# Sixteen-batch mixer: value rows made once, gate mixing without negated weights, next tokens normalised on ScalarE

## The chip, the cores and the metric

One core of a Trainium2 chip runs the whole program in one launch. The metric is the device time of that launch in microseconds; three runs of the kernel before gave 1888.82, 1890.0 and 1893.94 us, so the time before is 1890.0 us (median).

## The reference

Sixteen batches of 512 tokens with 256 features go through one adaptive layer-norm block: first a mixer (windowed attention beside a state-space scan), then a dense MLP, then a top-2 mixture of eight experts. Only the mixer is touched by the change. Cut to that part:

```python
h  = layernorm(x) * (1 + ca) + sa              # per-batch scale and shift
xn = layernorm(h) * ln1_g + ln1_b
q, k, v = split(xn @ W_qkv)                    # 16 heads of 16
# windows of 64 queries see the 64 keys before the window and their own 64, banded
attn = softmax(q @ k_window / 4, masked) @ v_window @ W_O + b_O
g = sigmoid(xn @ W_g + b_g)
states[t] = A * states[t-1] + drive[t];   y = states @ C_w
h1 = h + g * attn + (1 - g) * y                # then the MLP half of the block
```

## The kernel before

The mixer works on one batch at a time in a loop (`body(b, last)` on each engine, from line 755 on TensorE, 835 on ScalarE, 967 on VectorE, 1103 on GpSimd, 537 on the SyncE DMA queue). The program is written by hand with semaphores; each engine runs its list in order, and a wait stops everything behind it on that engine.

A batch has 8 windows. TensorE first makes queries (2 groups of 6 products of 512 columns) and drive (6), then value rows. A window n needs the values of 128 tokens: 64 before it and its own 64. So the kernel computes value rows for eight overlapping groups of 128 tokens (`value_rows(u)`, u = 0 to 3, each 2 windows x 6 products of 256 columns), and ScalarE copies them to V (L849). Then a loop over steps s = 0 to 10: scores of window s with queries on the partitions (L668, L673), row maxima on VectorE (L987), a transpose of them (L783) and a copy to `shift` (L1011), scores of window s-1 with keys on the partitions (L687 to L699), exp on ScalarE (L856), the products with V and the denominators of window s-2 (L715, L721), reciprocal and multiplication on VectorE (L993, L997) for s-3, the high half on ScalarE (L866), the low half on GpSimd (L1116). `on` has two buffers, so L997 of window n waits for the low half of window n-2. The calls of `layer_norms` in VectorE's body fix where it does statistics of other tensors between them.

The output products of four groups of 128 tokens (`outputs(b, t)`) make in one bank att - y (products with W_O, with the negated C_w called `nc`, and the bias) beside y. With tanh of half the gate in `mix`, VectorE forms ((tanh + 1) * (att - y)) * 0.5 + y (L954, L957), and GpSimd adds the residual `hres` in L1122 to give x1. SyncE stores x1 (L571) after the fourth of these additions. In its list the next things are the four spreads of the next batch's keys into `Kz` (L543), which the first scores of the next batch wait for (`k_spread`), and the copy of h to `hres` (L548).

Beside this, the next batch is prepared: VectorE takes statistics of its x (L888) and seeds an inverse root (L91 to L95), GpSimd refines it in 12 small steps (L102 to L105), VectorE normalises x (L919, `s_norm0`), GpSimd modulates to h in two passes (L1097, L1100), VectorE takes the statistics of h at step 2, seeds at step 3, GpSimd refines 8 columns and makes two shift columns (L1088, L1090), and VectorE normalises h at step 8.

## Time and profile before

| what | value |
|---|---|
| median of three runs | 1890.0 us |
| profiled execution | 1881.76 us (its span 1880.0 us) |
| TensorE busy | 1708.9 us (91%) |
| VectorE busy | 1400.1 us (74%) |
| GpSimd busy | 1053.0 us (56%) |
| ScalarE busy | 932.8 us (50%) |
| mixer stage, from the rows of drive and of x1 | about 40 to 814 us of the span |

The span is cut in instructions with a start and a length; a wait is shown as the idle time ahead of an instruction, with the engine and line that ended it. One engine's idle time only costs something if the work that sets the end is behind it.

### The profile page before, as it was taken

To read this page: it belongs to the slowest core of one execution; us is meant where nothing else is said; L and a number is where in the kernel's file an instruction comes from. 1 tells how busy PE (TensorE), PEld (TensorE's weight loads), DVE (VectorE), ACT (ScalarE), POOL (GpSimd) and SP (SyncE) were. 2 spreads that over 40 slices of the span, in tenths; PEclk is the share of its full clock that TensorE was granted. 3 is DMA by queue.
4 is the path that set the end of the run, shared out by engine and by line. 5 is a ranking of instruction groups with operands and counts; after the bars stand their busy time and mean duration, and the time that the engine had idled before them with its cause. 6 is when DMAs were issued, how large, how long until landed. Compare 5 with 4: busy or idle time off the path is not lost. (4 is left out here: it accounts for less than half of the span.)

```text
span 1880.0 us, 65175 instructions
## 1 busy us (share of the span) xinstructions
PE 1708.9 (91%) x23024; PEld 1322.8 (70%) x23025; DVE 1400.1 (74%) x3235; ACT 932.8 (50%) x1738; POOL 1053.0 (56%) x1304
## 2 busy tenths in 40 slices
PE   4999999999999999889999999925999999999996
PEld 1777777777767777656666666614888888888886
DVE  7788888888888888548988888862666666666665
ACT  3444444444444444346665556503555555555553
POOL 5333333333333333335888888863676666666664
PEclk7999999999999999999999999967999999999999
DMA  5222222322232222235445455414776677777775
GB/s 160 86 74 75 70 71 75 76 75 76 76 76 76 76 75 59 58 105 175 152 157 155 127 141 149 147 40 93 133 134 131 129 133 134 133 130 130 130 133 72
DMA packets 244091, 201.94 MB, mean 107 GB/s; under 512 B 115524, under 2 KB 224775, under 8 KB 243776
## 3 DMA queue, kind: packets, MB, share of 16 engines
q1 hardware_dynamic: 189696, 123.93, 25.8%
q0 software_dynamic: 36352, 56.78, 16.2%
q10 hardware_dynamic: 17856, 18.37, 2.9%
q8 instruction: 162, 2.65, 0.6%
q14 instruction: 25, 0.20, 0.0%
HBM read 109.14 MB, written 62.38 MB: 91 GB/s over the span
## 5 line engine op out<-in xcount | busy, mean ns | idle before, releaser
L1970 POOL DMA_INDIRECT out<-experts_y,experts_entry x144 | 236.1, 1640 | 151.3 <-DVE experts_y L1946 113.7
L1889 ACT ACTIVATE experts_g<-experts_pg,x_b 128x256 f32<-128x256 f32 x288 | 120.7, 470 | 204.4 <-PE experts_pv L132 201.4
L856 ACT ACTIVATE mixer_prob<-mixer_sc 128x1024 f32<-128x1024 f32 x128 | 131.3, 1025 | 163.5 <-PE mixer_sc L699 163.5
L1911 DVE TENSOR_SCALAR experts_v<-experts_v 128x512 f32<-128x512 f32 x144 | 62.5, 434 | 181.8 <-ACT experts_v L1889 181.8
L130 PE MATMUL experts_pg<-experts_xT,x_w 128*128 128x256 f16 x576 | 158.0, 274 | 38.3 <-DMA experts_xT<-experts_rows 33.3
L1960 POOL DMA_INDIRECT experts_rows<-scratch_xs,experts_entry x144 | 153.2, 1064 | 68.8 <-issue 50.1
L1603 POOL DMA_INDIRECT scratch_queue<-mlp_entry,mlp_slot x128 | 150.6, 1177 | 41.6 <-issue 36.0
L987 DVE TENSOR_REDUCE w_mx<-mixer_sc 128x8 bf16<-128x1024 f32 x128 | 156.3, 1221 | 22.8 <-PE mixer_sc L673 22.8
L1116 POOL TENSOR_TENSOR mixer_oTl<-mixer_on,mixer_oTh 128x128 f16<-128x128 f32 x128 | 54.7, 433 | 187.4 <-ACT mixer_oTh L866 187.2
L130 PE MATMUL experts_py<-x_w,experts_hh 128*128 x576 | 157.1, 273 | 2.0 <-DVE experts_hl L1923 2.0
L131 PE MATMUL experts_pg<-experts_xT,x_w 128*128 128x256 f16 x576 | 157.8, 274 | 0.0
L132 PE MATMUL experts_pg<-experts_xT,x_w 128*128 128x256 f16 x576 | 157.8, 274 | 0.0
L130 PE MATMUL experts_pv<-experts_xT,x_w 128*128 128x256 f16 x576 | 157.7, 274 | 0.0
L132 PE MATMUL experts_pv<-experts_xT,x_w 128*128 128x256 f16 x576 | 157.7, 274 | 0.0
L131 PE MATMUL experts_pv<-experts_xT,x_w 128*128 128x256 f16 x576 | 157.7, 274 | 0.0
L132 PE MATMUL experts_py<-x_w,experts_hl 128*128 x576 | 157.1, 273 | 0.0
L131 PE MATMUL experts_py<-x_w,experts_hh 128*128 x576 | 157.1, 273 | 0.0
L130 PE MATMUL mlp_po<-w_w_hi,mlp_hidh 128*128 128x256 f16 x512 | 139.6, 273 | 0.2 <-DVE mlp_hidl L1558 0.2
L131 PE MATMUL mlp_po<-w_w_lo,mlp_hidh 128*128 128x256 f16 x512 | 139.7, 273 | 0.0
L132 PE MATMUL mlp_po<-w_w_hi,mlp_hidl 128*128 128x256 f16 x512 | 139.6, 273 | 0.0
L699 PE MATMUL mixer_sc<-mixer_Qh,w_Kz 64*128 64x128 f16 x2048 | 129.1, 217 | 0.4 <-issue 0.4
L1889 ACT ACTIVATE experts_v<-experts_pv,x_b 128x256 f32<-128x256 f32 x288 | 120.8, 479 | 0.0
(375 smaller groups left out, 5520.0 us busy)
## 6 DMA issues: line engine op xcount, KB each, us to landing
w_Kz<-mixer_Kt SPq DMA_DIRECT2D x64, 128.0 KB, 2.7
mixer_hres<-mixer_h SPq DMA_DIRECT2D x16, 512.0 KB, 4.4
scratch_xs<-scratch_mod SPq DMA_DIRECT2D x64, 128.0 KB, 3.5
scratch_x<-w_x SPq DMA_DIRECT2D x16, 512.0 KB, 2.9
scratch_n<-w_x SPq DMA_DIRECT2D x32, 256.0 KB, 2.3
w_nrm<-scratch_n SPq DMA_DIRECT2D x16, 512.0 KB, 5.2
mlp_stage<-in_x_w SPq DMA_DIRECT2D x16, 512.0 KB, 4.0
mlp_xb<-scratch_x SPq DMA_DIRECT2D x16, 512.0 KB
```

The costliest lines, as they stand in the source:

```text
L130: pe.matmul(out, lhs[0], rhs[0], start=start, stop=False)
L131: pe.matmul(out, lhs[0], rhs[1], start=False, stop=False)
L132: return pe.matmul(out, lhs[1], rhs[0], start=False, stop=stop)
L699: last = pe.matmul(sc[:, 2 + h, at:at + P], Kz[half_rows(h), j, i, c, keys], queries(q, h, c, n), start=False, stop=(c + j == 2 and i == 1))
L856: act.activation(prob[:, n % 2, :].rearrange("p (c j) -> p c j", c=2), sc[:, 2:4, :], ACT.Exp, scale=SCALE).then_inc(exped.sem, 1)
L987: dve.tensor_reduce(mx[:, s % 2, :].rearrange("p (h r) -> p h r", h=2)[:, :, 0:4], sc[:, 0:2, :].rearrange("p h (j k) -> p h j k", j=4), A ...
L1116: pool.tensor_tensor(oTl[:, :, tok], on[:, n % 2, :, :], oTh[:, :, tok], ALU.subtract).then_inc(oT_lo.sem, 1)
L1603: pool.indirect_dma_start(out=scratch["queue"], out_offset=bass.IndirectOffsetOnAxis(ap=slot[:, q, 2 * t + k:2 * t + k + 1], axis=0), in_= ...
L1889: act.activation(dst[:, q, f * ROWS:(f + 1) * ROWS], bank[:, q, f * ROWS:(f + 1) * ROWS], fn, bias=x["b1"][:, bass.ds(e, 1), bias + 2 * q ...
L1911: dve.tensor_scalar(v[:, q, :], v[:, q, :], -8.0, 10.0, ALU.max, ALU.min).then_inc(v_cut.sem, 1)
L1960: pool.indirect_dma_start(out=rows[:, s, t, :], out_offset=None, in_=scratch["xs"], in_offset=bass.IndirectOffsetOnAxis(ap=entry[:, s, t, ...
L1970: pool.indirect_dma_start(out=out, out_offset=bass.IndirectOffsetOnAxis(ap=entry[:, s, t, 0:1].bitcast(I32), axis=0), in_=y[:, s % 2, t, : ...
```

## The change

Value rows are computed for the four groups of 128 tokens only (24 products instead of 48); they are the rows of the odd windows. Four transfers on the SyncE queue move the halves to where the even windows need them. The products with `nc` go (12 per batch). Instead GpSimd turns tanh into the gate (0.5 t + 0.5) in two passes, VectorE forms share = att * gate and mix = (gate - 1) * y, and GpSimd makes x1 = (share + hres) - mix in two passes per group of tokens. x of the next batch is normalised on ScalarE with scale and shift columns, so GpSimd makes two more small columns before it. The first gate products move ahead of the first transpose.

```diff
@@ SyncE, body
                 sp.dma_start(hres[:], h[:]).then_inc(h_kept.sem, 16)
+                for u in range(2):
+                    sp.wait_ge(v_sb.sem, v_sb.at(b, u + 1))
+                    t, later = slice(2 * u, 2 * u + 2), slice(2 * u + 1, min(2 * u + 3, TT))
+                    sp.dma_start(V[WIN:P, 0, t], V[0:WIN, 1, t]).then_inc(v_moved[u].sem, 16)
+                    sp.dma_start(V[0:WIN, 0, later], V[WIN:P, 1, later.start - 1:later.stop - 1]
+                                 ).then_inc(v_moved[u].sem, 16)
@@ TensorE
-                    t0 = WIN * (2 * u + i)
+                    t0 = WIN + P * (2 * u + i)
...
                 value_rows(0)
-                for u in (1, 2):
-                    pe.wait_ge(q_lo.sem, q_lo.at(b, 2 * u))
-                    value_rows(u)
+                pe.wait_ge(mixed.sem, mixed.at(b, 0))
+                value_rows(1)
...
+                if n % 4 == 0:
+                    pe.wait_ge(v_moved[n // 4].sem, v_moved[n // 4].at(b, 32))
...
-                hi_lo_products(pe, att, [sth[:, tok], stl[:, tok]], [a[:, 0, :] for a in w["nc"]], False, False)
...
                     if s == 0:
-                        pe.wait_ge(mixed.sem, mixed.at(b, 0))
-                        value_rows(3)
+                        made_once(b, (start.low, 6), (start.bsplit, 16 * 9))
+                        gates(b, 0)
@@ ScalarE
+            def normalize_x(b):
+                act.wait_ge(s_rstd.sem, s_rstd.at(b, ROOTS))
+                act.wait_ge(xT_mm.sem, xT_mm.at(b, 0))
+                for t in range(TT):
+                    act.activation(nrm[:, t, :], x[:, t, :], ACT.Identity, bias=off[:, t:t + 1],
+                                   scale=rs[:, t:t + 1]).then_inc(s_norm0.sem, 1)
...
-                for u in range(4):
+                for u in range(2):
                     act.wait_ge(v_mm.sem, v_mm.at(b, u + 1))
...
+                if not last:
+                    normalize_x(b + 1)
@@ VectorE
-                dve.scalar_tensor_tensor(out=mix[:, t, :], in0=mix[:, t, :], scalar=1.0, in1=out_bank[t][:, 0:D],
-                                         op0=ALU.add, op1=ALU.mult).then_inc(gated.sem, 1)
+                dve.tensor_tensor(share[:, t, :], out_bank[t][:, 0:D], mix[:, t, :], ALU.mult).then_inc(gated.sem, 1)
                 dve.wait_ge(gated.sem, gated.at(b, t + 1))
-                dve.scalar_tensor_tensor(out=mix[:, t, :], in0=mix[:, t, :], scalar=0.5,
-                                         in1=out_bank[t][:, D:], op0=ALU.mult, op1=ALU.add
-                                         ).then_inc(mixed.sem, 1)
+                dve.scalar_tensor_tensor(out=mix[:, t, :], in0=mix[:, t, :], scalar=-1.0, in1=out_bank[t][:, D:],
+                                         op0=ALU.add, op1=ALU.mult).then_inc(mixed.sem, 1)
...
-                if not last:
-                    layer_norms(dve, b + 1, 2)
@@ GpSimd
+                shifts = slice(0, TT) if half == 0 and cols.start == 0 else slice(TT, cols.stop)
+                if shifts.stop > shifts.start:
+                    pool.tensor_tensor(off[:, shifts], mv[:, shifts, 0], rs[:, shifts], ALU.mult).then_inc(s_rstd.sem, 1)
+                    wait_alone(pool, s_rstd.sem, s_rstd.at(b, ROOTS * done + NEWTON + 1), pool_passed)
+                    pool.tensor_scalar(off[:, shifts], off[:, shifts], -1.0, None, ALU.mult).then_inc(s_rstd.sem, 1)
...
                 inverse_deviation(NB if last else b + 1, 1)
+                for u in range(2):
+                    wait_alone(pool, gate_sb.sem, gate_sb.at(b, u + 1), pool_passed)
+                    pool.tensor_scalar(mix[:, 2 * u:2 * u + 2, :], mix[:, 2 * u:2 * u + 2, :], 0.5, 0.5, ALU.mult,
+                                       ALU.add).then_inc(opened.sem, 1)
...
                 for t in range(TT):
+                    pool.wait_ge(gated.sem, gated.at(b, t + 1))
+                    pool.tensor_tensor(x1[:, t, :], share[:, t, :], hres[:, t, :], ALU.add).then_inc(x1_part.sem, 1)
+                    pool.wait_ge(x1_part.sem, x1_part.at(b, t + 1))
                     pool.wait_ge(mixed.sem, mixed.at(b, t + 1))
-                    pool.tensor_tensor(x1[:, t, :], mix[:, t, :], hres[:, t, :], ALU.add).then_inc(x1_sb.sem, 1)
+                    pool.tensor_tensor(x1[:, t, :], x1[:, t, :], mix[:, t, :], ALU.subtract).then_inc(x1_sb.sem, 1)
```

## Rows read from the trace of the kernel before

**Rows 1.** The mixer's steady part: busy us of each engine (instructions), clock, DMA.

```profile
94.00:705.00 611.00, 581.32 (x11722) 432.05 (x11723) 504.37 (x1110) 296.15 (x485) 237.65 (x528) 1.00 0.28 75
```

**Rows 2.** TensorE's waits, 141 to 705 us: total, times, longest.

```profile
PE mixer_sc L687 <- DVE w_shift L1011: 14.5, 48, 0.4
```

**Rows 3.** Timeline of TensorE in one batch: start, length, [idle before].

```profile
382.58 0.27 PE L130 MATMUL mixer_sc<-w_v_hi,w_xTh 128*128 128x256 f16 x1
...
386.61 0.39 PE L668 MATMUL mixer_sc<-w_maskq,w_twoI 64*128 64x512 bf16 x2
...
389.00 0.23 PE L783 MATMUL mixer_pm<-w_identb,w_mx 128*128 128x128 bf16 x1 [0.36 <-DVE w_mx L987]
...
407.17 0.39 PE L687 MATMUL mixer_sc<-w_twoI,w_maskq 64*128 64x512 bf16 x2 [0.23 <-DVE w_shift L1011]
...
416.71 0.27 PE L130 MATMUL mixer_pm<-w_nc_hi,mixer_sth 128*128 128x256 f16 x1
...
423.41 0.38 PE L130 MATMUL mixer_sc<-w_xTh,w_qk_hi 128*128 128x512 f16 x1
...
426.44 0.39 PE L130 MATMUL mixer_pj<-w_xTh,w_qk_hi 128*128 128x512 f16 x1 [0.28 <-issue]
```

**Rows 4.** Timeline of VectorE in the same batch.

```profile
386.43 1.38 DVE L919 TENSOR_SCALAR w_nrm<-mixer_x,mixer_mv,mixer_rs 128x256 f32<-128x256 f32 x4 [1.84 <-POOL mixer_rs L105]
387.73 1.21 DVE L987 TENSOR_REDUCE w_mx<-mixer_sc 128x8 bf16<-128x1024 f32 x1
...
389.41 2.00 DVE L1015 TENSOR_TENSOR_SCAN mixer_st<-w_A,mixer_drv 128x512 f32<-128x512 f32 x1
...
392.51 1.40 DVE L909 BATCH_NORM_STATS2 mixer_stats<-w_x 128x6 f32<-128x256 f32 x4
...
396.14 1.37 DVE L888 BATCH_NORM_STATS2 mixer_stats<-mixer_h 128x6 f32<-128x256 f32 x4
...
406.69 0.29 DVE L997 TENSOR_TENSOR mixer_on<-mixer_pv,mixer_rden 128x128 f32<-128x128 f32 x1 [0.43 <-POOL mixer_oTl L1116]
...
426.81 0.69 DVE L964 TENSOR_TENSOR mixer_Kt<-mixer_sc,mixer_Kt 128x512 f16<-128x512 f32 x1 [0.60 <-ACT mixer_Kt L826]
```

**Rows 5.** Timeline of GpSimd in the same batch.

```profile
386.19 0.20 POOL L105 TENSOR_TENSOR mixer_rs<-mixer_rs,mixer_nt 128x4 f32<-128x4 f32 x1 [0.18 <-POOL mixer_nt L104]
...
390.40 3.16 POOL L1100 TENSOR_TENSOR mixer_h<-mixer_h,mixer_shsc 128x1024 f32<-128x1024 f32 x1
...
405.97 0.23 POOL L1090 TENSOR_SCALAR mixer_off<-mixer_off 128x4 f32<-128x4 f32 x1 [0.20 <-POOL mixer_off L1088]
406.16 0.81 POOL L1116 TENSOR_TENSOR mixer_oTl<-mixer_on,mixer_oTh 128x128 f16<-128x128 f32 x2
...
420.96 0.48 POOL L1116 TENSOR_TENSOR mixer_oTl<-mixer_on,mixer_oTh 128x128 f16<-128x128 f32 x1 [3.01 <-ACT mixer_oTh L866]
...
424.56 0.72 POOL L1122 TENSOR_TENSOR w_x<-mixer_mix,mixer_hres 128x256 f32<-128x256 f32 x1 [0.20 <-DVE mixer_mix L957]
```

**Rows 6.** Timeline of the SyncE queue at the batch's end: start and issue time.

```profile
425.45 0.41 SPq L571 DMA_DIRECT2D scratch_x<-w_x  x1
427.53 3.38 SPq L543 DMA_DIRECT2D w_Kz<-mixer_Kt  x4
```

**Rows 7.** DMA issues of the page: count, KB each, us to landing.

```profile
w_Kz<-mixer_Kt SPq DMA_DIRECT2D x64, 128.0 KB, 2.7
mixer_hres<-mixer_h SPq DMA_DIRECT2D x16, 512.0 KB, 4.4
```

**Rows 8.** GpSimd's line 1122: length in ns, min/median/max, first and last start.

```profile
L1122 POOL TENSOR_TENSOR w_x<-mixer_mix,mixer_hres x64: 721/727/1174, 85.8 to 813.4; 128x256 f32<-128x256 f32 x64
```

**Rows 9.** Groups by shape: GpSimd and ScalarE; busy us, mean ns.

```profile
L378 POOL TENSOR_SCALAR_AFFINE_SELECT w_pick<-w_pick 128x512 bf16<-128x512 bf16 x1 | 0.6, 634 | 0.1
L1108 POOL TENSOR_TENSOR mixer_stl<-mixer_st,mixer_sth 128x512 f16<-128x512 f32 x15 | 17.4, 1161 | 7.0 <-ACT mixer_sth L860 7.0
L820 ACT ACTIVATE w_x<-w_x,mixer_off,mixer_rs 128x256 f32<-128x256 f32 x56 | 30.5, 591 | 0.0
```

More of the change, by code:

```diff
@@ L48 @@
 SEED, NEWTON, SHIFT = 3, 12, 2
+ROOTS = NEWTON + SHIFT
 ROOT = 13
@@ L317, in parity @@
         dve.tensor_reduce(self.w["parity"][:], self.maskg[:], AX.X, ALU.add).then_inc(self.shaped.sem, 1)
-    def negate(self, dve):
-        dve.wait_ge(self.low.sem, 6)
-        for part in range(2):
-            dve.tensor_scalar(self.w["nc"][part][:], self.w["c"][part][:], -1.0, None, ALU.mult
-                              ).then_inc(self.shaped.sem, 1)
     def split_rows(self, pool):
@@ L422, in mixer @@
         nt = m.sb("nt", [P, 2 * TT])
-        off = m.sb("off", [P, TT])
+        off = m.sb("off", [P, 2 * TT])
         xTf = m.sb("xTf", [P, KD, L])
@@ L440, in mixer @@
         mix = m.sb("mix", [P, TT, D])
+        share = m.sb("share", [P, TT, D])
         sc = m.ps("sc", [P, 4, 512])
@@ L449, in mixer @@
         drive_bank = sc[:, 2, :]
-        v_bank = [sc[:, 3, :], pj[:, 0, :], pj[:, 1, :], pv[:]]
+        v_bank = [sc[:, 3, :], pv[:]]
         gate_bank = [pj[:, 0, :], pj[:, 1, :]]
@@ L476, in mixer @@
         k_spread = m.counter("k_spread", 64)
-        v_mm = m.counter("v_mm", 4)
-        v_sb = m.counter("v_sb", 4)
+        v_mm = m.counter("v_mm", 2)
+        v_sb = m.counter("v_sb", 2)
+        v_moved = [m.counter(f"v_moved{u}", 32) for u in range(2)]
         drive_mm = m.counter("drive_mm", 1)
@@ L497, in mixer @@
         gate_sb = m.counter("gate_sb", 2)
+        opened = m.counter("opened", 2)
         gated = m.counter("gated", TT)
+        x1_part = m.counter("x1_part", TT)
         mixed = m.counter("mixed", TT)
@@ L776, in body @@
                     if s == NW:
-                        made_once(b, (start.shaped, 3))
+                        made_once(b, (start.shaped, 1))
                         outputs(b, 0)
@@ L783, in body @@
                         pe.transpose(maxT, mx[:, s % 2, :], w["identb"][:]).then_inc(maxT_mm.sem, 1)
-                    if s == 0:
-                        made_once(b, (start.low, 6), (start.bsplit, 16 * 9))
-                        gates(b, 0)
                     if s == NW + 1:
@@ L814, in normalize_x1 @@
             def normalize_x1(b, tiles):
-                done = (NB, NEWTON) if isinstance(b, int) and b == NB - 2 else (b + 2, 2 * NEWTON)
-                act.wait_ge(s_rstd.sem, s_rstd.at(done[0], done[1] + SHIFT))
+                done = (NB, ROOTS) if isinstance(b, int) and b == NB - 2 else (b + 2, 2 * ROOTS)
+                act.wait_ge(s_rstd.sem, s_rstd.at(*done))
                 act.wait_ge(x1_out.sem, x1_out.at(b + 1, 0))
                 for t in tiles:
-                    act.activation(x1[:, t, :], x1[:, t, :], ACT.Identity, bias=off[:, t:t + 1],
+                    act.activation(x1[:, t, :], x1[:, t, :], ACT.Identity, bias=off[:, TT + t:TT + t + 1],
                                    scale=rs[:, TT + t:TT + t + 1]).then_inc(n1_sb.sem, 1)
+            def normalize_x(b):
[4 more added lines that the diff above has]
+                                   scale=rs[:, t:t + 1]).then_inc(s_norm0.sem, 1)
             def high_keys(b):
@@ L916, in normalize @@
         def normalize(dve, b, src, half, done):
-            dve.wait_ge(s_rstd.sem, s_rstd.at(b, NEWTON + half * (NEWTON + SHIFT)))
+            dve.wait_ge(s_rstd.sem, s_rstd.at(b, ROOTS * (half + 1)))
             for t in range(TT):
@@ L928, in layer_norms @@
                 aggregate(dve, b, 0)
-            if part == 2:
-                dve.wait_ge(xT_mm.sem, xT_mm.at(b, 0))
-                normalize(dve, b, x, 0, s_norm0)
             if part == 5:
@@ L980, in body @@
                         start.low_part(dve, j, start.low)
-                    start.negate(dve)
-                if not last:
-                    layer_norms(dve, b + 1, 2)
                 for s in steps:
@@ L1026, in refine @@
             def refine(half):
-                n = NEWTON * half
+                n = ROOTS * half
                 for step in [lambda: dve.tensor_scalar(ve[:, 0:TT], ve[:, 0:TT], -0.5, None, ALU.mult)] + 3 * [
@@ L1036, in refine @@
                     dve.wait_ge(s_rstd.sem, n)
-                dve.sem_inc(s_rstd.sem, NEWTON + (SHIFT if half else 0) - 10)
+                dve.sem_inc(s_rstd.sem, ROOTS - 10)
             def normalize_first(src, done):
@@ L1084, in inverse_deviation @@
                 cols = columns_of(b, half)
-                refine_inverse_root(pool, s_rstd, b, NEWTON * done, ve[:, cols], rs[:, cols], nt[:, cols], pool_passed)
-                if cols.stop > TT:
-                    n = NEWTON * (done + 1)
-                    pool.tensor_tensor(off[:], mv[:, TT:, 0], rs[:, TT:], ALU.mult).then_inc(s_rstd.sem, 1)
-                    wait_alone(pool, s_rstd.sem, s_rstd.at(b, n + 1), pool_passed)
-                    pool.tensor_scalar(off[:], off[:], -1.0, None, ALU.mult).then_inc(s_rstd.sem, 1)
-                elif half == 1:
+                refine_inverse_root(pool, s_rstd, b, ROOTS * done, ve[:, cols], rs[:, cols], nt[:, cols], pool_passed)
+                shifts = slice(0, TT) if half == 0 and cols.start == 0 else slice(TT, cols.stop)
[3 more added lines that the diff above has]
+                    pool.tensor_scalar(off[:, shifts], off[:, shifts], -1.0, None, ALU.mult).then_inc(s_rstd.sem, 1)
+                else:
                     pool.sem_inc(s_rstd.sem, SHIFT)
@@ L1128, in _ @@
             pool.wait_ge(h_first.sem, 8)
-            pool.wait_ge(s_rstd.sem, 2 * NEWTON + SHIFT)
+            pool.wait_ge(s_rstd.sem, 2 * ROOTS)
             pool.sem_inc(s_h.sem, 2)
@@ L2033, in program @@
                 halves("c", 1, D)
-                halves("nc", 1, D)
                 for name in ("bg3", "bo3"):
```

12 lines of the change are left out of this document (6 added, 6 removed).

## The prediction

> **What bounds the kernel now.** I first read the totals and the stretch that is touched. In the steady mixer TensorE is busy 581 of 611 us at full clock and VectorE 504 [rows 1]; GpSimd and ScalarE have room on average. One batch takes 47.7 us there (first query product at 378.70, the next batch's at 426.44 [rows 3]). So TensorE's work sets the end, but not alone: it stops about 2.3 us in each batch, mostly for VectorE's copy of the maxima, 48 times in 12 batches [rows 2]. The average hides where this happens, so I read one batch engine by engine [rows 3 to 6], and asked of each removed or added piece what is late there next. Three chains run close beside TensorE. (a) VectorE through steps 0 to 2, where the normalisation, the scan and two sets of statistics stand between the maxima [rows 4]. (b) GpSimd's refining, which ends at 406.16; its first low half follows at once, and VectorE's line 997 has waited 0.43 us for it at 406.69 [rows 4, 5]. TensorE's 0.23 us at 407.17 come from the copy behind line 997 [rows 3]. (c) The end of the batch: GpSimd's additions end at 425.28, SyncE then stores x1, and is ready 1.7 us before the low keys come at 427.50, from which it issues the key spreads [rows 4 to 6].
>
> **What goes.** Value products have 256 columns and follow each other every 0.109 us (from 382.58, twelve fill 1.31 us). 24 fewer are 2.62 us: 1.31 us ahead of the first scores (386.61) and the twelve between them and the transpose at 389.00 [rows 3]. These last are replaced there by the 14 gate products (1.53 us), which used to stand behind the transpose. The negated products are 3 in each of 4 groups, 12 x 0.109 = 1.31 us, all between 415.7 and the keys at 423.41 [rows 3]. TensorE is busy without a gap there, but the fourth group needs GpSimd's last low half, which ends at 421.44 and moves up only by the 0.33 us of the first group; it then releases TensorE at about 421.2 instead of 421.0 [rows 5]. I count 1.1 us. On VectorE the normalisation of x goes (1.38 us), and it was all that held the first maxima: scores were ready at 387.2, the reduction began at 387.73 [rows 4]. Sum of TensorE's work gone: 3.93 us a batch, 63 us in sixteen.
>
> **End of the batch.** GpSimd's 4 additions per batch become 8 passes. They can't start before the last low half (421.44 - 0.33 = 421.1) [rows 5]. One takes 0.727 us, up to 1.17 where VectorE's split of x runs beside it [rows 8]; 8 x 0.727 = 5.8, plus 0.1 to 0.2 for each wait on its own result, plus the slow one: the end is at 427.4 to 428.1, not 425.28. The keys are ready at 427.50 - 1.11 = 426.4. SyncE is in order: it sees x1 0.17 later, issues the store (0.41), and has the spreads behind it [rows 6], so they start at 428.2 to 428.9, where 426.4 would do. Against the next batch's first query product (Q, now at 425.33) that is Q + 2.9 to 3.6; it was Q + 1.1. From the first issue to the last landing I take 2.6 for three issues and 2.7 to land [rows 6, 7]: Q + 8.2 to 8.9. TensorE now reaches the first scores at Q + 7.9 - 1.3 = 6.6 [rows 3], so 1.31 us gained there turn into a wait of 1.6 to 2.3 us. The store's 512 KB just ahead of the spreads may add up to half a microsecond.
>
> **Steps 0 to 2.** First scores at about Q + 8.6 instead of 7.9; the reduction starts 0.6 later, at Q + 9.2, where it was Q + 9.0 with the normalisation ahead. Gate products fill the time to the transpose. From there VectorE carries the chain: copy, scan 2.0, reduction 1.2, statistics of x1 1.4 [rows 4]. It had small gaps (0.2 to 0.4) waiting for TensorE, and these absorb the lateness. By the fourth reduction I get between -0.65 and +0.4 us against before; I take -0.1. The lower end has its own limit. The two small shift columns add 2 x 0.39 to GpSimd (386.39 to 387.2) [rows 5]; ScalarE's four normalisations take 4 x about 0.55 = 2.1 us [rows 9] against 1.38, so x is normalised at 389.4, not 387.8. h is ready at 395.1, or 395.4 if `hres` lands last (4.4 us after its issue) [rows 7]; it was 393.56, and VectorE asks for it at 396.14 [rows 4, 5]. Even if TensorE got 2.6 us back there, only 0.65 to 1.0 would pass this point. ScalarE's own new work is covered by its wait for the first key scores, and the V transfers (0.9 MB a batch behind `hres`) have some 7 us until window 0's values; if that cover went, each microsecond would be a TensorE wait.
>
> **The gates on GpSimd.** Two passes of 128x512 stand between the refining and the first low half, which line 997 already waits for. All of their length is new delay: line 997, the copy, TensorE. Behind it TensorE's steps take 2.84 us of products each and VectorE's 2.7, so it isn't caught up. No such pass is in the trace. From below: the one-input select of 512 bf16 elements, 0.634 us; from above the two-input subtraction of 512, 1.161 [rows 9]. I take 0.65, as it has one input, plus 0.05 for each wait: 1.4 us; the upper end gives 2.4. The Trainium skill (GPSIMD Engine Reference, sections Specifications and Performance versus the Vector engine) puts a simple one-input body at 1.03 cycles per element at 1.2 GHz, by estimate 0.44 us for 512 and a fixed part on top. By it the two would cost about 1.2 instead of 1.4. The rows agree in kind: two-input passes of 256 take 0.727 here [rows 8].
>
> **The sum.** Per batch: -0.1 (steps 0 to 2) + 1.4 (gates) - 1.1 (outputs) = +0.2; 14 batches: +3. First batch: the gates now stand ahead of the first transpose and wait for the nine bias rows, about +1. Last batch: the next stage waits for GpSimd's x1, so 2.6 for the longer additions and 1.4 for the gates: +4. Together +8 on the 1881.8 of the profiled execution, 1890. The three runs have their median 8.2 us above that execution (1890.0), so the forecast is 1898.
>
> **Rivals.** *Late keys don't matter, gates cheap:* the additions run close together, the front gives 0.65 and the gates cost 1.3: -0.45 a batch, -6 + 4 = -2, so 1888. For it: the front is short of its limit by little. Against: eight passes behind 421.1 can't end before 426.95. Chance 0.21. *Most of TensorE's saving counts:* line 997's wait isn't on the path and the front gives 1 us with 1.1 at the outputs: -2.1 a batch, 1860; in full 3.93 a batch, 1827. For it: TensorE is 95% busy [rows 1]. Against: the waits of rows 2 to 5, which stand in every batch. Chance 0.22. *Slower, by the SyncE order:* if the store's data hold the spreads back by 0.5 or more and the two gate passes cost 1.16 each, the front is +0.5 and the gates 2.4: +1.8 a batch, +25 + 5, so 1920. It decides when the last spread lands later than Q + 9. Chance 0.17. My own case (+0 to +0.8 a batch) has 0.40.
>
> **How the numbers follow.** About 0.3% (5.7 us) is what can be told from no change. My case lies two thirds beyond it on the slow side, with the third rival; the first rival is mostly no change. Faster 0.29, same 0.25, slower 0.46. The range 1866 to 1920 takes in the bounds of the unknown pass and of the key landing, and most of the second rival; left out are its full form and something worse than the third.
>
> **What would show it.** Right: in the trace after, TensorE waits 1.5 us or more for the key spreads ahead of the first scores in each batch; SyncE's store of x1 ends after the low keys; line 997 of window 2 waits about 1.8 us for the low half, and the step with it is 1.4 us longer; from outputs to keys 1.1 us less. Wrong: no wait at the first scores, or a GpSimd gate pass well off 0.65 us, or a steady batch under 47 us.

## The result, and the profile after

The changed kernel takes 1878.05 us (median of 10 runs, 1876.42 to 1883.06), the kernel before 1887.86 us (median of 10, 1881.93 to 1894.58). The ratio is 0.9957, with a 95% interval of 0.9942 to 0.9972: faster by 0.43%, beyond the 0.3% that can be told. The forecast was 1898, slower by 8; the time lies inside the range, and the sign is wrong. The profiled execution took 1877.69 us against the 1881.8 of before.

The steady stretch after, in the form of [rows 1]: length, then busy us (instructions) of TensorE, weight loads, VectorE, ScalarE and GpSimd, clock, share of DMA and GB/s.

```profile
94.00:705.00 611.00, 549.39 (x11393) 397.70 (x11392) 486.47 (x1089) 314.57 (x525) 296.36 (x649) 1.00 0.36 98
```

TensorE's busy time in such a stretch falls from 95 to 90%, but the time of a batch falls by far less: TensorE now waits. Its waits after, from 141 to 700 us, answer to [rows 2] (total us, times, longest); "issue" is a stop for which the profile shows no releaser.

```profile
PE mixer_sc L691 <- DVE w_shift L1014: 22.3, 45, 0.9
PE mixer_sc L672 <- DMA w_Kz<-mixer_Kt: 15.7, 12, 1.5
PE mixer_sc L699 <- issue: 9.4, 12, 1.3
PE mixer_pj L131 <- issue: 5.5, 12, 0.8
```

Twelve batches lie in it: 1.3 us each for the key spreads, 1.9 for the copy of the maxima (1.2 before), and 0.8 for a stop in the middle of window 4's score products, which the kernel before did not have. The waits of VectorE in the same stretch:

```profile
DVE mixer_on L1000 <- POOL mixer_oTl L1123: 20.7, 12, 1.7
...
DVE mixer_stats L898 <- POOL mixer_h L1103: 6.1, 12, 0.5
```

One batch after, engine by engine. TensorE (answers to [rows 3]): start, length, what, and in brackets the idle time before it.

```profile
370.55 0.39 PE L131 MATMUL mixer_pj<-w_xTh,w_qk_hi 128*128 128x512 f16 x1 [0.29 <-issue]
...
378.73 0.39 PE L672 MATMUL mixer_sc<-w_maskq,w_twoI 64*128 64x512 bf16 x2 [1.50 <-DMA w_Kz<-mixer_Kt]
...
397.24 0.23 PE L699 MATMUL mixer_sc<-w_shift,w_pick 64*128 64x128 bf16 x1 [1.26 <-issue]
```

VectorE ([rows 4]), where the scan now takes 1.21 us and not 2.00:

```profile
379.40 1.23 DVE L990 TENSOR_REDUCE w_mx<-mixer_sc 128x8 bf16<-128x1024 f32 x1 [2.67 <-PE mixer_sc L677]
...
381.21 1.21 DVE L1018 TENSOR_TENSOR_SCAN mixer_st<-w_A,mixer_drv 128x512 f32<-128x512 f32 x1
...
387.05 1.41 DVE L898 BATCH_NORM_STATS2 mixer_stats<-mixer_h 128x6 f32<-128x256 f32 x4 [0.51 <-POOL mixer_h L1103]
...
398.93 0.29 DVE L1000 TENSOR_TENSOR mixer_on<-mixer_pv,mixer_rden 128x128 f32<-128x128 f32 x1 [1.73 <-POOL mixer_oTl L1123]
...
417.91 0.69 DVE L970 TENSOR_TENSOR mixer_Kt<-mixer_sc,mixer_Kt 128x512 f16<-128x512 f32 x1 [0.60 <-ACT mixer_Kt L834]
```

GpSimd ([rows 5]): the modulation's two passes begin later, at 381.69 behind ScalarE's normalisation; the two gate passes (L1115) stand ahead of the first low half.

```profile
381.69 2.90 POOL L1100 TENSOR_TENSOR mixer_h<-w_nrm,mixer_shsc 128x1024 f32<-128x1024 f32 x1 [2.36 <-ACT w_nrm L828]
384.66 2.36 POOL L1103 TENSOR_TENSOR mixer_h<-mixer_h,mixer_shsc 128x1024 f32<-128x1024 f32 x1
...
397.21 1.22 POOL L1115 TENSOR_SCALAR mixer_mix<-mixer_mix 128x512 f32<-128x512 f32 x2
398.39 0.81 POOL L1123 TENSOR_TENSOR mixer_oTl<-mixer_on,mixer_oTh 128x128 f16<-128x128 f32 x2
...
413.30 1.17 POOL L1129 TENSOR_TENSOR w_x<-mixer_share,mixer_hres 128x256 f32<-128x256 f32 x1
...
419.01 0.72 POOL L1132 TENSOR_TENSOR w_x<-w_x,mixer_mix 128x256 f32<-128x256 f32 x1
```

And SyncE ([rows 6]): the spreads leave 2.2 us after the keys' end at 418.60, behind the store.

```profile
419.89 0.41 SPq L576 DMA_DIRECT2D scratch_x<-w_x  x1
420.77 2.81 SPq L542 DMA_DIRECT2D w_Kz<-mixer_Kt  x4
```

To compare kernels I cut each batch at VectorE's instructions: from the second low-keys instruction to the start of the fourth reduction (front), on to the eighth (middle), on to the next low keys (tail). Means over twelve middle batches, worked out from the VectorE timelines. "Scan" is the length of VectorE's scan instruction. The ratios come from runs of each kernel made beside runs of the kernel before (its medians there 1884.9 to 1887.9 us), so they differ by up to 0.2% from the quotients of the medians. A is the value rows made once, with the first gate products ahead of the first transpose, B the mixing without negated weights (gate passes and eight additions on GpSimd), C the normalisation on ScalarE:

```
us                      batch  front  middle  tail*  scan   median  ratio to before [95%]
before                  47.89  18.79  12.70  16.40  2.00   1887.86
A+B+C (the change)      46.60  17.54  14.25  14.81  1.22   1878.05  0.9957 [0.9942, 0.9972]
e8  A                   47.37  18.65  12.72  16.00  1.99   1876.01  0.9950 [0.9935, 0.9966]
e9  B                   48.33  19.62  13.91  14.80  2.17   1898.41  1.0069 [1.0053, 1.0084]
e10 C                   48.36  19.03  13.23  16.11  1.22   1888.34  1.0015 [1.0001, 1.0030]
e1  A+B                 47.30  18.60  13.90  14.80  2.00   1883.54  0.9994 [0.9981, 1.0007]
e2  A+C                 46.07  17.08  12.98  16.00  1.21   1861.21  0.9872 [0.9853, 0.9891]
e3  B+C                 49.30  20.32  14.18  14.80  1.21   1911.01  1.0128 [1.0109, 1.0147]
e4  gate passes later   46.11  17.52  13.77  14.82  1.22   1866.57  0.9898 [0.9881, 0.9916]
e5  spreads first       46.30  17.07  14.43  14.80  1.22   1868.25  0.9897 [0.9879, 0.9916]
e6  e4 + e5             45.69  17.08  13.79  14.82  1.22   1859.29  0.9868 [0.9846, 0.9891]
e11 e2 + spreads first  46.12  17.07  12.94  16.11  1.21   1869.82  0.9905 [0.9886, 0.9924]
e12 e1, scan alone      47.62  18.55  14.27  14.80  1.21   1888.49  1.0010 [0.9996, 1.0024]
e13 60 more waits       54.42  25.61  14.01  14.80  1.22   1991.00  1.0557 [1.0531, 1.0584]
e14 e11 + h in halves   45.50  15.90  13.38  16.22  1.22   1856.05  0.9830 [0.9812, 0.9849]
e15 e2 + h in halves    45.27  15.94  13.27  16.06  1.21   1845.48  0.9799 [0.9774, 0.9825]
e16 30 more products    48.89  20.01  14.01  14.87  2.80   1910.94  1.0115 [1.0075, 1.0155]
* tail from the start of the eighth reduction; steps may differ from the batch by rounding
```

Before to after: front -1.25, middle +1.55, tail -1.60, sum -1.29 a batch; fourteen batches are -18. The cut that ends the first batch comes 0.4 later (91.64 against 91.24), and from the cut that begins the last batch to its store of x1 it takes 60.6 us, not 53.0: 7.6 more. That leaves -10: the next stage's first product stands at 810.0, not 819.4. The stages behind the mixer took between 1060 and 1072 us in the profiled executions of all these kernels, in no order of the parts, so a difference of a few us between two kernels is read from the batches and not from their totals.

### The profile page after: what moved, and what is told of

Same layout as the page of the kernel before. It is cut to its first block and busy times, and to the rows that moved or that the text cites. A ratio compares the mean times of both kernels' runs of the same rounds, so it can differ in the third digit from the quotient of the medians.

```text
span 1875.8 us, 64291 instructions
## 1 busy us (share of the span) xinstructions
PE 1659.5 (88%) x22448; PEld 1270.1 (68%) x22449; DVE 1369.3 (73%) x3173; ACT 943.4 (50%) x1766; POOL 1125.6 (60%) x1430
## 3 DMA queue, kind: packets, MB, share of 16 engines
q8 instruction: 161, 2.64, 0.6%
## 5 line engine op out<-in xcount | busy, mean ns | idle before, releaser
L1613 POOL DMA_INDIRECT scratch_queue<-mlp_entry,mlp_slot x128 | 158.2, 1236 | 41.6 <-issue 36.0
L699 PE MATMUL mixer_sc<-w_shift,w_pick 64*128 64x128 bf16 x1024 | 116.4, 218 | 10.1 <-issue 10.1
```

Of the source, the lines that this page charges most:

```text
L699: pe.matmul(sc[:, 2 + h, at:at + P], w["pick"][r, 2 * c + j, :], w["shift"][r, n % 2, :], start=False, stop=False)
L1613: pool.indirect_dma_start(out=scratch["queue"], out_offset=bass.IndirectOffsetOnAxis(ap=slot[:, q, 2 * t + k:2 * t + k + 1], axis=0), in_= ...
```

## The experiments

**The change in parts (e1 to e3, then e8 to e10).** e1 puts the normalisation back on VectorE:

```diff
-                if not last:
-                    normalize_x(b + 1)
+            if part == 2:
+                dve.wait_ge(xT_mm.sem, xT_mm.at(b, 0))
+                normalize(dve, b, x, 0, s_norm0)
```

> The changed kernel with x of the next batch normalised on VectorE again (GpSimd makes no shift columns for it). Theory 1: the scan ran 1.21 us instead of 2.0 in the changed kernel because GpSimd's first modulation pass, which now starts later, no longer runs beside it; with the normalisation back on VectorE that pass starts about 1.4 us earlier, the scan is 2.0 us again, and VectorE has 1.4 us more ahead of the first maxima: +0.8 to +1.0 us a batch, +12 to +15 us against the changed kernel. Theory 2: the statistics of h wait for h (0.5 us in the changed kernel), and h comes 1.4 us earlier here, so that the time falls by 0.3 to 0.5 us a batch, -4 to -7 us.

e2 puts the negated weights back, and with them the old mixing and the four additions:

```diff
+                hi_lo_products(pe, att, [sth[:, tok], stl[:, tok]], [a[:, 0, :] for a in w["nc"]], False, False)
-                for u in range(2):
-                    wait_alone(pool, gate_sb.sem, gate_sb.at(b, u + 1), pool_passed)
```

> The changed kernel with the products with negated weights back (12 a batch), the old mixing on VectorE and one addition per group on GpSimd, no gate passes. Theory 1 (the chains of the prediction): 1.3 us gained at line 1000 of window 2, 1.1 to 1.3 lost at the outputs, the wait for the key spreads gone but its 1.3 us given back to the wait for h; the last batch ends about 4 us sooner: -3 to -6 us in all against the changed kernel. Theory 2: TensorE is the bound and its 1.31 us a batch count in full: +17 to +21 us.

e3 makes the value rows of all windows by products again, with the gates behind the transpose and no V transfers:

```diff
-        v_bank = [sc[:, 3, :], pv[:]]
+        v_bank = [sc[:, 3, :], pj[:, 0, :], pj[:, 1, :], pv[:]]
...
-                    sp.dma_start(V[WIN:P, 0, t], V[0:WIN, 1, t]).then_inc(v_moved[u].sem, 16)
...
-                        gates(b, 0)
+                        value_rows(3)
```

> The changed kernel with the value rows computed for all eight windows again, 24 more products a batch, no transfers of V, and the first gate products behind the first transpose. Theory 1: the fourth gap after the transpose comes back, the second maxima start 0.8 us later, and the stretch up to the fourth maxima is 0.7 to 1.0 us longer: +10 to +15 us against the changed kernel. Theory 2: the stretch is held by the wait for h anyway, and the values cost nothing: 0 to +3 us. Theory 3: TensorE's 2.62 us count in full: +35 to +40 us.

e8, e9 and e10 are the kernel before with one part alone, so their diffs are those of the change.

> The kernel before with the value part alone: value rows once, transfers, gates ahead of the first transpose; normalisation on VectorE and negated weights as before. Theory 1: VectorE's chain (normalisation, first maxima, scan beside GpSimd's pass, 2.0 us) still holds the front, so of TensorE's 2.6 us a batch only 0.5 to 1.0 come through: -8 to -15 us against the kernel before. Theory 2: the part is worth the same as in the changed kernel, where taking it away cost 33 us: -30 us or more.

> The kernel before with the mixing part alone: no products with negated weights, gate passes and eight additions on GpSimd. Theory 1 (the terms of the prediction): +1.3 to 1.5 us at the low half of window 0, -1.1 at the outputs, and the key spreads come late, up to 1 us a batch in front: +1.2 to +1.5 a batch and 3 at the end, +18 to +24 us against the kernel before. Theory 2: TensorE is the bound: -1.3 a batch, -18 us.

> The kernel before with x of the next batch normalised on ScalarE, and nothing else. Theory 1: TensorE's value and gate products hold the front once VectorE's 1.4 us are gone, the scan is 1.2 us, the first maxima start 0.5 us sooner, and the fourth 0.3 to 0.8: -4 to -11 us against the kernel before. Theory 2: h comes 1.7 us later and the statistics of h then hold the stretch: 0 to +4 us.

Measured, by the ratios times 1888: A alone -9 us, C alone +3 (at the edge of its interval), A and C together -24, where the parts add up to about -7. B costs 13 alone and 16 on top of A and C; of these 16, the steady batches carry 7 (46.60 against 46.07) and the last batch nearly all the rest (60.6 us from its cut to its store of x1, against 51.9 in e2). So the change holds one part that undoes most of what the other two bring. Why A needs C can be read from TensorE's waits. In e8 (values alone) TensorE's saved products turn into a wait at the transpose, since the normalisation of 1.4 us still holds VectorE's first reduction:

```profile
PE mixer_pm L794 <- DVE w_mx L1002: 20.7, 12, 1.9
```

That is 1.7 us a batch, and its front gains 0.14 only. In e10 the reduction is free and TensorE's products, still as many as before, hold it. Its first reduction comes 0.33 earlier, but its front is not shorter: +0.24 on average, and about nothing in most batches; two of the twelve batches have stops of TensorE of 2.0 us and more and are 3 to 5 us long beyond the others, which is where its longer average batch comes from. In e2 both are gone: -1.71. What releases the first maxima is the later of two, and only taking both away moves it. e3 says the same from the other side: with C in place, taking A away costs 2.70 us a batch (49.30 against 46.60), all of the 2.62 us of TensorE's products, where A alone brings 0.52.

**The two new places of waiting (e4, e5, e6).** e4 puts the gate passes after the low half of window 3:

```diff
-                for u in range(2):
-                    wait_alone(pool, gate_sb.sem, gate_sb.at(b, u + 1), pool_passed)
...
+                    if n == 3:
+                        for u in range(2):
+                            wait_alone(pool, gate_sb.sem, gate_sb.at(b, u + 1), pool_passed)
```

> The changed kernel with GpSimd's two gate passes behind the low half of window 3 instead of ahead of that of window 0. Theory 1: VectorE's line 1000 of window 2 no longer waits 1.7 us but 0.4, and the step is 1.2 us shorter: -15 to -18 us against the changed kernel. Theory 2: TensorE has a stop of 1.26 us within its score products of the step before, which the trace puts down to nothing it shows; it lies beside the wait now and takes its place: -2 to -5 us.

e5 issues the key spreads ahead of the store of x1 of the batch before, and e6 is both:

```diff
+                if not (isinstance(b, int) and b == 0):
+                    store_x1(b - 1)
...
-                sp.wait_ge(x1_sb.sem, x1_sb.at(b, TT))
```

> The changed kernel with SyncE's order turned: the key spreads of a batch are issued before the store of the x1 of the batch before, so they no longer stand behind GpSimd's eight additions. Theory 1: the wait for the key spreads (1.3 us a batch) goes, the first maxima start 1.3 us sooner, but the statistics of h then wait 1 us longer for h, as they do in the kernel with the negated weights (1.4 us a batch): 0.4 to 0.5 us a batch, and 4 us in the last batch, where the spreads waited 4.7 us: -9 to -12 us against the changed kernel. Theory 2: the wait counts in full: -20 to -24 us.

> The changed kernel with both orders turned: key spreads ahead of the store of x1, and the gate passes behind the low half of window 3. Theory 1: the two gains lie in different stretches of the batch (steps 0 to 2 and steps 5 to 7) and add up: 0.3 and 0.5 us a batch, 45.8 us a batch and -17 to -21 us against the changed kernel. Theory 2: once one wait goes, TensorE's stops with no cause in the trace grow, and the second gain is lost: -10 us.

e4: from window 2's copy to its `on` the time falls from 10.55 to 9.35 us, by all of the two passes, but the batch falls by 0.49. Line 1000's wait of 1.7 us is gone, and TensorE's stop in window 4 stays as it was, with nothing to hide it:

```profile
PE mixer_sc L699 <- issue: 8.9, 12, 1.3
...
DVE mixer_on L1000 <- POOL mixer_oTl L1119: 6.4, 12, 0.5
```

The step with the stop is 3.80 us in e4, 4.19 after, 2.86 before. e5: no wait for the spreads is left, the first reduction comes 1.16 us earlier, and the batch gains 0.30. The next row, of e5, is why: h isn't ready, and VectorE waits 1.2 us for it in each batch, 0.5 in the kernel after.

```profile
DVE mixer_stats L904 <- POOL mixer_h L1109: 14.4, 12, 1.5
```

The step with this wait is 0.70 longer (4.16 against 3.46). e6 gains 0.91 a batch, the sum of both within 0.12: the two places are in series.

**Who is next behind the spreads (e11, e14, e15).** e11 is e2 with e5's order.

> The kernel with the negated weights back (the changed kernel less its mixing part) and the spreads issued ahead of the store of x1. Theory 1: with four additions the spreads did not wait for GpSimd there, so a steady batch stays at 46.07 us, and only the last batch gains, where store and load of the next stage stood ahead of the spreads: 0 to -4 us against the kernel with the negated weights. Theory 2: the store now runs beside the V transfers and delays h's copy: 0 to +4 us.

The steady batch didn't move (46.12 against 46.07), since e2's four additions let the spreads go in time; by the ratios it is 6 us slower than e2, with intervals that just overlap, and the next stage's first product stands 3.6 us later (797.8 against 794.2). More than these 3.6 isn't shown: e11's profiled execution is the fastest of its four, 4.6 us above that of e2. e14 adds to e11 the modulation in two halves, so that VectorE's statistics of h begin on the first half; e15 is the same without the changed order of SyncE:

```diff
+                for u in range(2):
+                    t = slice(2 * u, 2 * u + 2)
+                    pool.wait_ge(s_norm0.sem, s_norm0.at(b, 2 * u + 2))
+                    pool.tensor_tensor(h[:, t], nrm[:, t], shsc[:, 1:2, :].to_broadcast([P, 2, D]), ALU.mult
+                                       ).then_inc(opened.sem, 1)
```

> The kernel with the negated weights back and the spreads first, and GpSimd's modulation in two halves of two token groups, each begun as soon as its two groups are normalised; the statistics of h start on the first half. Theory 1: with values and normalisation both changed, h is what ends the wait in steps 0 to 2 (VectorE waits 1.4 us for it a batch); it comes about 1 us earlier and half its statistics earlier still: 0.7 to 1.3 us a batch, -10 to -18 us against the same kernel with whole passes. Theory 2: something else ends last there (TensorE's waits for the copies), and the time moves by less than 0.3 us a batch.

> The kernel with the negated weights back and modulation in halves, with SyncE's order as in the changed kernel (x1 stored ahead of the spreads). Theory 1: the spreads never waited for four additions, and turning the order only cost in the last batch (a wait of 2.1 us for V's transfers), so this one has the same 45.5 us a batch and ends 2 to 6 us sooner than with the spreads first: 1850 to 1854 us. Theory 2: the order makes no difference: 1856 us.

The step in which h is due falls from 4.45 to 3.29 us (e14) and from 4.40 to 3.24 (e15), the batch by 0.62 and 0.80. In e14 the wait is 0.3 us, for the second half:

```profile
378.46 0.75 DVE L911 BATCH_NORM_STATS2 mixer_stats<-mixer_h 128x6 f32<-128x256 f32 x2 [0.30 <-POOL mixer_h L1121]
```

So h was the limit behind the spreads. e15 takes 1845.48 us (1844.07 to 1852.7), 0.9799 [0.9774, 0.9825]: 2.0% below the kernel before, and by the ratios 1.6% below the change.

**The scan (e12).** e1's GpSimd runs its modulation beside the scan. e12 makes it wait for the scan's end:

```diff
+                pool.wait_ge(scanned.sem, scanned.at(b, 0))
```

> The changed kernel with x normalised on VectorE again, and GpSimd's first modulation pass held until the scan has ended. Theory 1: the scan is 2.0 us where that pass runs beside it and 1.2 where it does not: here 1.2 us again, though all else in front of it is as in the kernel with the normalisation on VectorE; the second maxima come 0.8 us sooner, h about 2 us later, and the time moves by -0.3 to +0.6 us a batch. Theory 2: the scan's length comes from what is ahead of it on VectorE or from its place in the batch, and stays at 2.0 us.

Groups of the stretch 141 to 700 (busy us, mean ns), e1 first, then e12:

```profile
L1021 DVE TENSOR_TENSOR_SCAN mixer_st<-w_A,mixer_drv 128x512 f32<-128x512 f32 x12 | 24.0, 2001 | 0.0
```
```profile
L1106 POOL TENSOR_TENSOR mixer_h<-mixer_h,mixer_shsc 128x1024 f32<-128x1024 f32 x12 | 37.8, 3154 | 0.9
```
```profile
L1021 DVE TENSOR_TENSOR_SCAN mixer_st<-w_A,mixer_drv 128x512 f32<-128x512 f32 x12 | 14.6, 1214 | 0.0
```
```profile
L1107 POOL TENSOR_TENSOR mixer_h<-mixer_h,mixer_shsc 128x1024 f32<-128x1024 f32 x12 | 28.4, 2364 | 0.9
```

Apart the two instructions take 1.21 and 2.36 us, in e1 2.00 and 3.15. But "beside" is not exact enough, as the kernel after shows: there the first modulation pass still begins before the scan has ended (381.69, the scan running from 381.21 to 382.42), and the scan has its 1.21 us; it is the pass that is longer (2.90). The kernel before, where the scan begins within the first pass:

```profile
387.97 2.35 POOL L1097 TENSOR_TENSOR mixer_h<-w_nrm,mixer_shsc 128x1024 f32<-128x1024 f32 x1 [1.58 <-DVE w_nrm L919]
```

It ends at 390.32 with its full speed. The scan, begun at 389.41 with 0.91 us of the pass left, is 0.79 longer than alone; the second pass, begun at 390.40 with 1.01 us of the scan left, is 0.80 longer than alone. e16, whose products let the scan begin still earlier in the pass, has the same with other numbers:

```profile
395.71 2.35 POOL L1104 TENSOR_TENSOR mixer_h<-w_nrm,mixer_shsc 128x1024 f32<-128x1024 f32 x1 [2.36 <-ACT w_nrm L832]
...
396.35 2.79 DVE L1022 TENSOR_TENSOR_SCAN mixer_st<-w_A,mixer_drv 128x512 f32<-128x512 f32 x1
```

Here 1.71 us of the pass were left, and the scan is 1.58 longer. In one batch of e16 the scan begins 0.04 us ahead of the pass (at 640.83 and 640.87): the scan takes 1.21 us and the pass 3.33. In every batch in which a scan began within a pass of 128x1024 (before, e1, e8, e9, e16) the pass kept its 2.35 us and the scan's length grew by what was left of the pass less 0.13 to 0.15 us; in every batch in which such a pass began within a scan (these, and after and e4) the pass grew by what was left of the scan less 0.19 to 0.22. So the two don't slow each other evenly: the one that is already running keeps its length, and the other gets nearly nowhere until it has ended.

In e12 the step with the scan is 0.80 shorter (2.81 against 3.61), and the front gains 0.05 only, since h comes later and VectorE waits 0.9 us for it. So keeping the pass away from the scan is worth its 0.8 only if h isn't delayed by it.

**The stop without a releaser (e13, e16).** After, TensorE stops at L699 in twelve batches of twelve, 0.8 us on average and 1.3 at most; before, it stopped for up to 0.4 at the products of window 6, in six batches of twelve. Both kernels' stops stand within runs of products that wait for nothing shown. e13 puts 60 satisfied waits ahead of the spreads, to move the code behind them; e16 puts 30 products there, whose result is overwritten:

```diff
+                        for _ in range(60):
+                            wait_alone(pe, v_mm.sem, v_mm.at(b, 0), dve_passed)
```
```diff
+                        pe.wait_ge(q_lo.sem, q_lo.at(b, 4))
+                        for i in range(30):
+                            r = half_rows(i % 2)
+                            pe.matmul(sc[:, i % 2, 0:P], w["pick"][r, 0, :], w["twoI"][r, :], start=True, stop=True)
```

> The changed kernel with 60 more instructions on TensorE in each batch, waits that are already met, ahead of the wait for the key spreads, where TensorE waits 1.3 us anyway. Theory 1: the stop of 1.26 us within the score products of window 4, which the trace puts down to nothing, belongs to a place in TensorE's instruction stream: it moves 60 instructions (30 products with their weight loads) earlier in the loop, to another line, or goes, if the supply of instructions has caught up. Theory 2: it belongs to a moment of the batch (a transfer, another engine) and stays at the same line. The time moves by less than 0.5 us a batch either way.

> The changed kernel with 30 more small products on TensorE in each batch (they write a bank that is overwritten next), ahead of its wait for the key spreads, of which they fill about 0.9 of 1.3 us. Theory 1: the stop of 1.26 us in the score products of window 4 belongs to a place in TensorE's instruction stream, and moves 60 instructions earlier in the loop, out of line 699's last pair. Theory 2: it belongs to a moment of the batch and stays where it is. A batch stays within 0.5 us of 46.6 in both, unless the new place is on no wait: then +1 us a batch.

In e13 no stop at L699 is left, but it tells nothing of the cause: the waits took 7.4 us a batch by themselves, and everything behind them had other time.

```profile
PE mixer_sc L672 <- issue: 73.7, 10, 7.5
```

e16's stop at L699 is gone, but TensorE also stands longer at the spreads there, up to 2.6 us:

```profile
PE mixer_sc L691 <- DVE w_shift L1018: 35.4, 44, 1.5
PE mixer_sc L672 <- DMA w_Kz<-mixer_Kt: 17.1, 12, 2.6
```

It is gone from e1 too, whose TensorE program is that of the change. So the place in the code alone doesn't decide it; whether the moment does isn't settled by these runs. e16's batch is 2.3 us longer, which neither theory had; 1.7 of it is in the step with the scan, by the order of scan and pass shown above.

**Expected and measured.** The differences in us of the whole time, by the ratios times 1888, with those of a steady batch:

```
run  against   expected (theory 1; others)         measured  a batch  which came
e1   after     +12 to +15; -4 to -7                    +7     +0.70   1 in kind (scan 2.00), smaller
e2   after     -3 to -6; +17 to +21                   -16     -0.53   1 a batch; the last batch not priced
e3   after     +10 to +15; 0 to +3; +35 to +40        +32     +2.70   3 a batch
e4   after     -15 to -18; -2 to -5                   -11     -0.49   between the two
e5   after     -9 to -12; -20 to -24                  -11     -0.30   1
e6   after     -17 to -21; -10                        -17     -0.91   1, at its edge
e8   before    -8 to -15; -30 or more                  -9     -0.52   1
e9   before    +18 to +24; -18                        +13     +0.44   1 in sign, smaller
e10  before    -4 to -11; 0 to +4                      +3     +0.47   2 in size, by two batches' stops
e11  e2        0 to -4; 0 to +4                        +6     +0.05   neither
e12  e1        -0.3 to +0.6 a batch; scan stays 2.0    +3     +0.32   1
e14  e11       -10 to -18; under 0.3 a batch          -14     -0.62   1
e15  e14       -2 to -6; none                          -6     -0.23   1, at its edge
e13  after     under 0.5 a batch                     +113     +7.8    neither
e16  after     under 0.5, or +1 a batch               +30     +2.3    neither
```

e9 is low mostly by its tail: I expected up to 1 us for late keys and 1.3 to 1.5 for the gates, and they measured 0.8 and 1.2, but its tail of -1.60 is 0.5 below the -1.1 that I took, by the stop that the kernel before has there.

## Why the sign was wrong, step by step

**Outputs to keys: right.** Forecast -1.1. With the negated products back the time from the last copy to the keys is 13.60 us (e2), without them 12.47: -1.13. The other 0.47 of the tail's -1.60 (14.07 from copy to keys before, 13.60 in e2, with the same products) was a stop of the kernel before, which no term of the sum had; that it went is luck. In its rows 16 products take 1.18 us from the first to what follows them at 415.72, where e2's take 0.56; only part of this is shown as idle time:

```profile
414.54 0.60 PE L721 MATMUL mixer_pv<-mixer_prob,w_halfone 128*32 128x128 f32 x11
415.37 0.42 PE L721 MATMUL mixer_pv<-mixer_prob,w_halfone 128*32 128x128 f32 x5 [0.23 <-issue]
```

**The gates on GpSimd: right, with a stop beside them that I had not priced.** Forecast 0.65 for a pass and +1.4 for both; a pass takes 0.624, and the pair holds the first low half back by 1.22. In e9 and e1, which have no stop at window 4, the middle is 1.21 and 1.20 us longer than before: there the price is that of the two passes, by the path I had argued. In the change it grew by 1.55. e4, which takes all of the delay away, gives back only 0.49: of what is left, about 1 us is TensorE's stop in window 4, which the late low half hides in part. So the two lie beside each other, and that their sum comes near my 1.4 is in part luck.

**The key spreads: the wait came, smaller.** Forecast: issued 1.8 to 2.5 us after the keys, landed at Q + 8.2 to 8.9, TensorE waiting 1.6 to 2.3 us. Measured: issued 2.2 late, scores at Q + 8.2 in the batch shown (378.73 - 370.55) and Q + 8.0 on average over twelve, where I took 8.6; a wait of 1.3 on average, 1.5 at most. A spread takes 2.5 us from issue to landing by the profile after, where [rows 7] had 2.7, and from the first issue to the scores it is 4.95 us (373.78 to 378.73), where I took 2.6 + 2.7; the half microsecond for the store ahead of them did not show. By the VectorE cut the first reduction is 0.51 earlier than before, where I had it 0.2 later. (Against Q it went from 9.15 to 8.66 on average; my 9.0 was read from one batch.)

**Steps 0 to 2: the step that failed.** Forecast -0.1 a batch, measured -1.25; that is 1.15 x 14 = 16 us, and is the largest part of the 18 us between 8 slower and 10 faster. (The tail's stop gave 7 more; the middle took 2 and the ends 3 back.) Two terms of it were mis-sized. The larger, 0.7 us, is the reduction just named: I had the keys let the first scores begin at Q + 8.6, and they let them begin at Q + 8.0, ahead of my whole range of 8.2 to 8.9. The other, 0.4, is the chain behind it. From the first to the fourth reduction I had it 0.3 shorter; it went from 9.83 to 9.09. By steps this is -0.71 in the first, -0.65 in the second (TensorE no longer comes late there) and +0.62 in the third, in which VectorE waits for h.

For the first of these steps I wrote "scan 2.0" and kept [rows 4] as a constant. The length was that of a scan begun within GpSimd's first modulation pass. The change delays that pass by ScalarE's normalisation, which I had worked out (x normalised at 389.4, not 387.8), and then I did not ask which of the two would now begin first. The scan took 1.21 us in the after kernel. e12 shows the length and its cause; e1 (A and B, with the pass where it was) has the scan at 2.00 and the front at 18.60, 1.06 above the change's: 0.77 of that is ahead of the first reduction, for the normalisation, and 0.28 behind it. So the scan is the constant that I had wrong, but what its 0.8 us bring is small as long as h limits the stretch: 0.28 here, 0.05 in e12. The Trainium skill (GPSIMD Engine Reference, section Specifications) says that GpSimd's interfaces to the on-chip memory are shared with VectorE and contend with VectorE instructions that have two inputs there, as the scan has; the runs agree, with 0.8 us more for the one that begins second in the kernel before.

**The limit at h: right, and reached.** I said that even with more time given back only 0.65 to 1.0 us would pass h. The after kernel waits 0.5 us for it, e5 1.2, e2 1.4, and halving the modulation frees 1.16 at that step.

**The ends: mis-sized at the last batch.** Forecast +1 and +4, measured +0.4 and +7.6. In the first batch TensorE waits 3.6 us for the bias rows, ahead of the transpose where the gates now stand:

```profile
PE mixer_pj L131 <- DMA w_b<-setup_parts: 3.6, 1, 3.6
```

This wait costs little, since TensorE waited in the first batch before as well (5.1 us for VectorE's low halves of the queries, 3.8 after); e8, which has it too (3.5), ends its first batch at 91.09, not later than before. In the last batch the longer additions show in full: x1 is stored 2.0 us after the low keys' start in a steady batch and 1.4 before it in the kernel before, 3.3 later, where I took 2.6. In addition TensorE waits up to 4.7 us for the spreads there (its waits from 700 to 830 us), which I had not priced; e5, without that wait, ends the mixer 8.5 us earlier, of which its steady batches give 4:

```profile
PE mixer_sc L672 <- DMA w_Kz<-mixer_Kt: 5.4, 2, 4.7
```

**The rivals.** *Most of TensorE's saving counts* had the sign and the front's 1 us, but not its reason: line 997's wait is on the path, and 1860 is the time of A and C without B (1861) by coincidence. With C in place TensorE's saved value products do count in full (e3), and B then takes 16 us back. *Late keys don't matter, gates cheap* had the sign of a steady batch and both its places (front 0.65 and gates 1.3; measured 1.25 and 1.55), with half the front. The store's price behind *slower, by the SyncE order* never showed, and e5 says how little the order costs: 11 us by the ratios, of which some 4 are the steady batches'. The sign of error I had named, a steady batch under 47 us, is what came: 46.60. Most of the signs of being right came as well: the store behind the low keys, line 997's wait (1.7 us, now L1000), 1.1 us less from outputs to keys. Each was a check of one place, and none of them a check of the stretch whose sum was wrong.

## What to carry to other kernels

A duration in a trace belongs to what was already running when the instruction began: when a change moves a GpSimd pass, ask whether it now begins ahead of or behind the two-input instructions of VectorE near it, price both from rows in which they are apart, and add to the second what is left of the first. Where two things hold the same release (here products and a normalisation ahead of the first maxima), each alone is worth little and the pair a lot, so try parts together before judging them. A change with several parts is worth measuring in parts: here one cost 16 us on top of the other two, which a sum with both signs in it had hidden. And the last batch wants a price of its own, since nothing behind it hides what comes late: half of these 16 us lie there.

## What the runs showed of the hardware

TensorE has stops that no wait in the trace explains. At the start of each batch's loop it stands 0.4 to 0.7 us on average in every kernel; others come up to once a batch, up to 2.0 us (e10), at a place that changes from kernel to kernel: products of window 6 before, of window 4 after, in e4, e5, e6 and e12, of window 3 in e3, none of these in e1 with the same TensorE program as e12. They add up to 1 us a batch (e3), so a small difference between two kernels can be theirs. The profile's page lists an instruction queue that moves 161 packets and 2.64 MB, about 16 KB each. The Trainium skill (Runtime: NRT & Kernel Launch, section Instruction fetch mechanics) says that instructions are refilled in blocks of 16 KiB and that a taken branch out of the fetched pages stalls; the size agrees with the packets, and a stop at the loop's start would fit it, but no run here shows that this stop or the others come from it. Their cause stays open.

A satisfied wait on TensorE's queue, an instruction of its own that also counts a semaphore up, took 0.12 us (60 in a row took 7.4 us, in e13).

VectorE's scan and GpSimd's two-input pass over 128x1024 wait for one another by the order in which they begin. The first keeps its length (1.21 or 2.35 us); the second is longer by what is left of the first, less 0.13 to 0.22 us. By this the scan took 1.21 us alone or begun first, 2.00 in the kernel before, 2.19 on average in e9 and 2.81 in e16.
